# Gates of the mixture attention: one round of selection per quarter of the heads, each made in the quarter before it is needed

## Chip, cores and metric

The kernel runs on all 8 cores of one Trainium2 chip. Each core computes 8 of the 64 batch entries (256 of the 2048 tokens) and, in the first stage, work on the others that it needs itself. The metric is the device time of the slowest core in microseconds (us), the median of several runs.

## What is computed

The reference adds three blocks to `x` (64 x 32 tokens, 256 wide): cross attention over 257 context rows per entry, a random-feature attention with 16 heads, and a block with mixture-of-experts attention and a feed-forward part. The change lies in the third, in its gates:

```
def _gate(x, Wsel):
    s = sigmoid(einsum('bsd,hed->bhse', x, Wsel))    # 16 heads, 8 experts
    _, idx = top_k(s, 2)
    return s * one_hot(idx, 8).sum(-2)
gv = _gate(x, Wsel_v);  v = einsum('bsd,bhse,hedp->bhsp', x, gv, Wv)
...
go = _gate(x, Wsel_o);  out = einsum('bhsp,bhse,hepd->bsd', o, go, Wo)
```

So each token has, for each of 16 heads, one choice of two experts out of eight for the values and one for the output.

## The kernel before

`perceive` makes the first two blocks (about 500 us of the span), `mixture_attention` the MoE attention, `feed_forward` the rest. Every engine has its program written out by hand, in order, with semaphores between them.

`mixture_attention` treats the 16 heads in four quarters of four heads (`QUARTERS`, `QHEADS`), and in each quarter both of the core's token tiles of 128 (`OWN` = 2). That makes 32 head steps, numbered here n = 8 x quarter + 4 x tile + head. The loads of a step on TensorE, in its program's order: `project_v(n)` (6 matmuls of 512 columns, L1880), `sum_v(n-1)` (L1888, waits for VectorE's `v`), `turn_o(n-2)` (L1895, waits for GpSimd's `gated_o`), in the last head of a tile `score` for the next tile (16 matmuls of 32 columns, L1865), `project_out(n-3)` (12 matmuls of 256 columns, L1907), and in the first two heads of a quarter's second tile `project_qk` for the next quarter (12 matmuls, L1845).

VectorE does in each step: `gate_v` (a product L1747 and a sum over experts L1751), `split_o` (L1755), then `later_gates(n)` where there is work in it. In a quarter's first tile (not in quarter 0) it splits two of four output weights (`split_wo`, L1431), in the second tile two of four value weights of the next quarter (`split_wv`, L1426), and before the gates of heads 1 and 2 the products of the rotary embedding for the next quarter (`rope_products`, L1723). Between tiles come `softmax_front` and `softmax_back` (L1730 to L1741) and `update_src` (L1759).

GpSimd does `gate_o` (L1524), `rotate` (L1518), and the other splits of the weights (L1426, L1431, L1442). ScalarE copies out of PSUM and rounds.

The gates are 14 small VectorE steps and a last product, in the functions `sigmoids`, `find_best`, `lowest_of_best`, `take_out_first`, `keep_gates`. Their logits for all quarters are there before the quarters begin. Round 0 makes the gates of quarter 0 ahead of step 0, on 16 rows of 8 per partition (128 elements). Round 1 makes those of quarters 1 to 3 together, on 384 elements, in steps 1 to 7 of quarter 0; its reciprocal is cut in three pieces of 128 (L1682) in steps 1, 2 and 3. `gate_v` waits for the rounds:

```
dve.wait_ge(gates_ready, 1 if q == 0 else 2)
```

Of the kernel before, what the change touches and what calls it, by code (L numbers as in the profile page):

```python
# [22 lines left out]
OWN = TILES // CORES  # L23
# [1309 lines left out]
QHEADS = 4  # L1333
QUARTERS = HEADS // QHEADS
# [7 lines left out]
def mixture_attention(nc, io, g):  # L1342
# [5 lines left out]
    with ExitStack() as ctx:  # L1348
        def sb(name, shape, dt=F32):
            return ctx.enter_context(nc.sbuf_tensor(name, shape, dt))  # L1350
# [4 lines left out]
        def sem(name):  # L1355
            return g.sem(name)
# [17 lines left out]
        CHOICES = 2 * QHEADS  # L1374
        gate = sb("mo_gate", [P, QUARTERS, OWN, 2, QHEADS, EXPERTS])
        gate_exp = sb("mo_gate_exp", [P, QUARTERS, OWN, CHOICES * EXPERTS])
        round_quarters = (slice(0, 1), slice(1, QUARTERS))
        most = (QUARTERS - 1) * OWN * CHOICES
        gate_den, sigmoid, rest, equal, ranked, first_best, second_best = (
            sb("mo_" + n, [P, most, EXPERTS]) for n in ("gate_den", "sigmoid", "rest", "equal", "ranked", "first_best", "second_best"))  # L1380
        top = sb("mo_top", [P, most])
# [14 lines left out]
        gate_logits_ready, gate_exps_ready, gate_step_done, gates_ready = sem("mo_gate_logits_ready"), sem("mo_gate_exps_ready"), sem("mo_gate_step_done"), sem("mo_gates_ready")  # L1396
# [32 lines left out]
        def split_wo(engine, ops, q, h):  # L1429
            engine.wait_ge(wo_rounded, QHEADS * q + h + 1)  # L1430
            ops.tensor_tensor(wo_lo[:, h], wo_raw[:, h], wo_hi[:, h].bitcast(F32), ALU.subtract).then_inc(wo_split[h % 2], 1)  # L1431
# [219 lines left out]
        def _(dve):  # L1651
# [11 lines left out]
            def after(r, k):  # L1663
                dve.wait_ge(gate_step_done, STEPS * r + k)

            def of_round(r, z):
                return z[:, 0:OWN * CHOICES * (round_quarters[r].stop - round_quarters[r].start)]

            def spread_top(r):
                own = of_round(r, top)  # L1670
                return own.unsqueeze(2).to_broadcast([P, own.shape[1], EXPERTS])

            def sigmoids(r, quarters):

                first, last = quarters.start == round_quarters[r].start, quarters.stop == round_quarters[r].stop
                if first:
                    dve.wait_ge(gate_exps_ready, OWN)
                    nc.vector.tensor_scalar(of_round(r, gate_den), gate_exp[:, round_quarters[r]].rearrange("p q t (c e) -> p (q t c) e", e=EXPERTS),
                                            1.0, None, ALU.add).then_inc(gate_step_done, 1)
                after(r, 1)  # L1680
                part = slice(*(OWN * CHOICES * (q - round_quarters[r].start) for q in (quarters.start, quarters.stop)))
                ins = nc.vector.reciprocal(sigmoid[:, part], gate_den[:, part])  # L1682
                if last:
                    ins.then_inc(gate_step_done, 1)

            def find_best(r, k, values):
                after(r, k)
                nc.vector.tensor_reduce(of_round(r, top), of_round(r, values), AX_X, ALU.max).then_inc(gate_step_done, 1)
                after(r, k + 1)
                nc.vector.tensor_tensor(of_round(r, equal), of_round(r, values), spread_top(r), ALU.is_equal).then_inc(gate_step_done, 1)  # L1690

            def lowest_of_best(r, k, chosen):

                after(r, k)
                nc.vector.tensor_tensor(of_round(r, ranked), of_round(r, equal), rank[:, :].unsqueeze(1).to_broadcast(list(of_round(r, equal).shape)), ALU.mult).then_inc(gate_step_done, 1)
                after(r, k + 1)
                nc.vector.tensor_reduce(of_round(r, top), of_round(r, ranked), AX_X, ALU.max).then_inc(gate_step_done, 1)
                after(r, k + 2)
                nc.vector.tensor_tensor(of_round(r, chosen), of_round(r, ranked), spread_top(r), ALU.is_equal).then_inc(gate_step_done, 1)

            def take_out_first(r):
                after(r, 7)
                nc.vector.scalar_tensor_tensor(of_round(r, rest), of_round(r, first_best), -2.0, of_round(r, sigmoid), ALU.mult, ALU.add).then_inc(gate_step_done, 1)

            def keep_gates(r):
                after(r, 13)
                nc.vector.tensor_tensor(of_round(r, equal), of_round(r, first_best), of_round(r, second_best), ALU.add).then_inc(gate_step_done, 1)
                after(r, 14)
                nc.vector.tensor_tensor(gate[:, round_quarters[r]].rearrange("p q t s h e -> p (q t s h) e"), of_round(r, equal), of_round(r, sigmoid), ALU.mult).then_inc(gates_ready, 1)
# [6 lines left out]
            def rope_products(w, part):  # L1716
                if w + part > 0:
                    dve.wait_ge(qk_rotated, w + part)
                dve.wait_ge(qk_projected, w + part + 1)
                pair = [P, 2, 2, P]  # L1720
                both = qkbank[:, :].rearrange("p (s a t) -> p a s t", s=2, a=2)
                for to, rope in ((same, rope_same), (cross, rope_cross)):
                    ins = nc.vector.tensor_tensor(to[:, :, :].rearrange("p a (s t) -> p a s t", s=2), both,  # L1723
                                                  rope[:, :].rearrange("p (s t) -> p s t", s=2).unsqueeze(1).to_broadcast(pair), ALU.mult)
                ins.then_inc(qk_products, 1)
# [16 lines left out]

            def gate_v(u, h):
                n, q, t = QHEADS * u + h, u // OWN, u % OWN
                dve.wait_ge(gates_ready, 1 if q == 0 else 2)
                dve.wait_ge(v_projected, n + 1)
                nc.vector.tensor_tensor(gated_v[:, h % 2].rearrange("p (e d) -> p e d", e=EXPERTS),  # L1747
                                        vbank[h % 2][:, :].rearrange("p (e d) -> p e d", e=EXPERTS),
                                        gate[:, q, t, 0, h].unsqueeze(2).to_broadcast([P, EXPERTS, MOE_DIM]), ALU.mult).then_inc(v_gated, 1)
                dve.wait_ge(v_gated, n + 1)  # L1750
                nc.vector.tensor_reduce(v[:, h], gated_v[:, h % 2].rearrange("p (e d) -> p d e", e=EXPERTS), AX_X, ALU.add).then_inc(v_ready, 1)  # L1751

            def split_o(n, h):
                dve.wait_ge(o_rounded, n + 1)
                nc.vector.tensor_tensor(o_lo[:, h % 2], gbank[:, :], o_hi[:, h % 2].bitcast(F32), ALU.subtract).then_inc(o_split, 1)  # L1755
# [5 lines left out]
            def step(q, t, slot, first, last, final):  # L1761
                u = OWN * q + t
                par = slot % 2
                for h in range(QHEADS):
                    n = QHEADS * u + h
                    if par == 1 and h in (1, 2) and not final:
                        rope_products(u + 1, h - 1)
                    if h == 0:
                        softmax_back(u)
                    gate_v(u, h)  # L1770
                    if not (first and h < 2):
                        split_o(n - 2, h)
                    if q == 0:
                        later_gates(n)
                    if t == 0 and not first and h % 2 == 1:
                        split_wo(dve, nc.vector, q, h)
                    if h == 3 and not last:
                        softmax_front(u + 1)
                    if final and not last and h == QHEADS - 1:
                        split_ff_biases(dve)  # L1780
                    if h == 3 and not first:
                        update_src(u - 1, (u - 1) % OWN, 1 - par)
                    if t == OWN - 1 and not final and h % 2 == 1:
                        split_wv(dve, nc.vector, q + 1, h)

            def later_gates(n):

                if 0 < n < QUARTERS:
                    sigmoids(1, slice(n, n + 1))
                if n == 3:  # L1790
                    find_best(1, 2, sigmoid)
                if n == 4:
                    lowest_of_best(1, 4, first_best)
                if n == 5:
                    take_out_first(1)
                    find_best(1, 8, rest)
                if n == 6:
                    lowest_of_best(1, 10, second_best)
                if n == 7:
                    keep_gates(1)  # L1800

            inverse_deviation_vector(nc, dve, g, rstd_sems, g.moments_kept, OWN)
            for t in range(OWN):
# [521 lines left out]
```

## Time and profile before

| | |
|---|---|
| median of 3 runs | 717.44 us (717.18 to 717.59) |
| the profiled execution | 716.21 us |
| its span on the slowest core (core 3) | 714.4 us |
| spans of cores 0 to 7 | 714.2, 705.7, 703.3, 714.4, 713.6, 708.7, 710.8, 710.1 us |
| mean granted TensorE clock | 0.959 to 0.976 of full |
| busy, share of the span | TensorE 90%, VectorE 67%, ScalarE 59%, GpSimd 50% |

The span runs from the first to the last instruction of a core; the execution's own time is 1.8 us more. PE is TensorE, PEld its weight loads, DVE VectorE, ACT ScalarE, POOL GpSimd. Times in the rows are counted from the start of the span. A bracket behind a row is the idle time of the engine just before it and what ended it. On this core the steps 2 to 31 of `project_v` lie between 529.7 and 671.0 us.

### The profile page before, as it was taken

The page shows a single profiled execution, that of the slowest core. Times are in us where ns is not written, and L with a number is a line of the kernel's source. Part 1 is how long each engine was busy: PE and PEld are TensorE (multiplying, and loading weights), DVE is VectorE, ACT ScalarE, POOL GpSimd, SP SyncE. Part 2 cuts the span into 40 slices and gives each one's busy share as a digit, 9 for nine tenths or more (in the row PEclk, how much of TensorE's full clock was granted, in tenths as well). Part 3 has the DMA queues.
Part 4 walks back from the last instruction along what each step waited for, and adds up shares of the span by engine and source line. Part 5 has one row for each costly group of instructions (what it writes and reads, how often), then busy time and mean ns, then how long its engine had stood idle before and what let it go on. Part 6 is the DMA issues. An engine that isn't in the chain of part 4 may idle for free. (4 is left out here: it accounts for less than half of the span.)

```text
span 714.4 us, 22671 instructions; the slowest of 8 cores (703.3 to 714.4 us)
## 1 busy us (share of the span) xinstructions
PE 645.6 (90%) x9159; PEld 587.3 (82%) x9159; DVE 479.3 (67%) x1010; ACT 422.0 (59%) x951; POOL 359.0 (50%) x564
## 2 busy tenths in 40 slices
PE   2989999999999999999999999967689899999975
PEld 2879998899899899898989988855578889898864
DVE  2555676675675675676676665665498899989763
ACT  2757776776766767768767666524432555556420
POOL 5574465465464454475574552440283375757320
PEclk9999999999999999999999999976798899999998
DMA  6251222331332312212121210000751052521000
GB/s 170 79 104 48 65 76 71 84 87 49 94 84 50 96 40 64 58 48 58 49 65 40 57 43 11 8 1 2 219 195 60 30 177 90 173 64 60 1 1 15
DMA packets 42674, 49.77 MB, mean 70 GB/s; under 512 B 24326, under 2 KB 28106, under 8 KB 42572
## 3 DMA queue, kind: packets, MB, share of 16 engines
q1 hardware_dynamic: 42572, 48.33, 24.0%
q8 instruction: 74, 1.21, 0.7%
q14 instruction: 28, 0.23, 0.1%
HBM read 45.94 MB, written 0.33 MB: 65 GB/s over the span
## 5 line engine op out<-in xcount | busy, mean ns | idle before, releaser
L402 POOL TENSOR_TENSOR xa_ctx_lo<-xa_ctx_ring,xa_ctx_hi 128x516 fp32r<-128x516 f32 x64 | 82.4, 1288 | 98.1 <-ACT xa_ctx_hi L539 98.1
L565 ACT ACTIVATE xa_probs<-xa_score,xa_neg_max 128x257 f32<-128x257 f32 x256 | 102.9, 484 | 31.8 <-DVE xa_neg_max L736 31.8
L731 DVE SCALAR_TENSOR_TENSOR xa_kT_lo<-xa_kbank,xa_bk,xa_kT_hi 128x258 fp32r<-128x258 f32 x128 | 61.7, 484 | 52.6 <-ACT xa_kT_hi L552 49.7
L740 DVE COPY xa_probsT<-xa_ptrans 128x512 f32<-128x512 f32 x63 | 43.6, 692 | 71.6 <-PE xa_ptrans L1073 71.2
L1039 PE MATMUL xa_kbank<-xa_ctx_hi,xa_wk_hi 128*128 128x258 f32 x256 | 79.7, 311 | 7.8 <-issue 4.6
L552 ACT ACTIVATE xa_kT_hi<-xa_kbank,xa_bk 128x258 fp32r<-128x258 f32 x128 | 61.4, 482 | 41.2 <-PE xa_kbank L1039 40.6
L736 DVE TENSOR_REDUCE xa_neg_max<-xa_score 128x2 f32<-128x514 f32 x128 | 82.1, 683 | 0.2 <-PE xa_score L1065 0.2
L1052 PE MATMUL xa_vbank<-xa_wv_hi,xa_ctx_hi 128*128 128x256 f32 x256 | 77.2, 302 | 0.0
L1073 PE MATMUL xa_ptrans<-ident,xa_probs 128*128 128x128 f32 x508 | 76.1, 272 | 0.9 <-DVE xa_lk_lo L768 0.7
L1039 PE MATMUL xa_kbank<-xa_ctx_hi,xa_wk_lo 128*128 128x258 f32 x256 | 73.3, 286 | 0.0
L1039 PE MATMUL xa_kbank<-xa_ctx_lo,xa_wk_hi 128*128 128x258 f32 x256 | 73.2, 286 | 0.0
L1052 PE MATMUL xa_vbank<-xa_wv_hi,xa_ctx_lo 128*128 128x256 f32 x256 | 71.8, 281 | 0.0
L1052 PE MATMUL xa_vbank<-xa_wv_lo,xa_ctx_hi 128*128 128x256 f32 x256 | 71.7, 280 | 0.0
L1524 POOL TENSOR_TENSOR mo_gated_o<-mo_o,mo_gate 128x512 f32<-128x512 f32 x32 | 37.1, 1159 | 56.1 <-ACT mo_o L1594 56.1
L558 ACT ACTIVATE xa_v<-xa_vbank 128x512 f32<-128x512 f32 x64 | 38.2, 598 | 43.3 <-PE xa_vbank L1052 43.3
L1073 PEld LDWEIGHTS xa_ptrans<-ident,xa_probs 128*128 128x128 f32 x508 | 58.6, 140 | 1.2 <-issue 1.0
L1039 PEld LDWEIGHTS xa_kbank<-xa_ctx_hi,xa_wk_hi 128*128 128x128 f32 x256 | 49.3, 192 | 11.5 <-issue 9.8
L1086 PEld LDWEIGHTS xa_vbank<-xa_v,xa_probsT 128*32 128x32 f32 x4096 | 41.3, 110 | 12.0 <-issue 7.9
L1086 PE MATMUL xa_vbank<-xa_v,xa_probsT 128*32 128x17 f32 x4096 | 47.4, 186 | 2.7 <-issue 2.7
L1039 PEld LDWEIGHTS xa_kbank<-xa_ctx_lo,xa_wk_hi 128*128 128x128 f32 x256 | 49.7, 194 | 0.0
L1039 PEld LDWEIGHTS xa_kbank<-xa_ctx_hi,xa_wk_lo 128*128 128x128 f32 x256 | 49.4, 193 | 0.0
L427 POOL TENSOR_TENSOR xa_last_part<-xa_v_last_rows,xa_probs 128x68 f32<-128x68 f32 x64 | 20.1, 314 | 57.8 <-issue 47.9
(365 smaller groups left out, 1905.9 us busy)
## 6 DMA issues: line engine op xcount, KB each, us to landing
xa_ctx_ring<-in_ctxT SPq DMA_DIRECT2D x64, 258.0 KB, 2.9
mo_wv_raw<-in_mo_wv SPq DMA_DIRECT2D x16, 512.0 KB, 4.3
mo_wo_raw<-in_mo_wo SPq DMA_DIRECT2D x16, 512.0 KB, 4.5
xa_o_rows<-xa_o_part SPq DMA_DIRECT2D x248, 8.0 KB, 1.8
xa_v_last_rows<-v_last_dram SPq DMA_DIRECT2D x64, 34.0 KB
mo_wqk_raw<-in_mo_wqk SPq DMA_DIRECT2D x4, 512.0 KB, 5.1
mo_wv_raw<-in_ff_w SPq DMA_DIRECT2D x4, 512.0 KB
x<-in_x SPq DMA_DIRECT2D x14, 128.0 KB, 2.7
```

The lines of the kernel that those rows point to most:

```text
L402: nc.gpsimd.tensor_tensor(ctx_lo[:, n % CTX_PARTS], ctx_ring[:, n % BPT], ctx_hi[:, n % CTX_PARTS].bitcast(F32), ALU.subtract).then_inc(ct ...
L552: nc.scalar.activation(kT_hi[:, n % 2, c], kbank[c][:, 0:KEY_COLS], ACT.Identity, bias=bk[:, c:c + 1]).then_inc(k_rounded[c], 1)
L558: nc.scalar.activation(v[:, n % 2, :, :, 0:HEAD_DIM], vbank[:, :].rearrange("p (c h d) -> p c h d", c=CH, h=HEADS), ACT.Copy).then_inc(v_c ...
L565: nc.scalar.activation(probs[:, n % 2, gr], score[:, gr, 0:KEYS], ACT.Exp, bias=neg_max[:, gr:gr + 1]).then_inc(probs_ready, 1)
L731: nc.vector.scalar_tensor_tensor(kT_lo[:, n % 2, c], kbank[c][:, 0:KEY_COLS], bk[:, c:c + 1], kT_hi[:, n % 2, c].bitcast(F32), ALU.add, AL ...
L736: nc.vector.tensor_reduce(neg_max[:, 2 * c:2 * c + 2], score[:, 2 * c:2 * c + 2, 0:KEYS], AX_X, ALU.max, negate=True).then_inc(max_ready, 1)
L740: nc.vector.tensor_copy(probsT[:, 1], ptrans[:, :]).then_inc(pT_copied[1], 1)
L1039: ins = nc.tensor.matmul(kbank[c][:, 0:KEY_COLS], w[:, d, feats], part[:, n % CTX_PARTS, d], start=(k == 0), stop=(k == 5))
L1052: ins = nc.tensor.matmul(vbank[:, c * DIM:(c + 1) * DIM], part[:, n % CTX_PARTS, d, keys], w[:, d], start=(k == 0), stop=(k == 5))
L1073: ins = nc.tensor.transpose(area[:, (2 * kc + gr) * P:(2 * kc + gr + 1) * P], probs[:, n % 2, 2 * c + gr, kc * P:(kc + 1) * P], g.ident[:, :])
L1086: ins = nc.tensor.matmul(heads_out[rows, gr], probsT[:, gr // 2, 2 * kc + gr % 2, rows], v[:, n % 2, kc, GROUP_HEADS * gr + j], start=(kc ...
L1524: nc.gpsimd.tensor_tensor(gated_o[:, h % 2].rearrange("p (e d) -> p e d", e=EXPERTS), o[:, h].unsqueeze(1).to_broadcast([P, EXPERTS, MOE_D ...
```

## The change

Rounds 1, 2 and 3 now make one quarter each, on 128 elements. Round r is made in the steps of quarter r - 1: the sum and the whole reciprocal in its step 1, and the other parts in its steps 3 to 7, as before. Quarter 3 has none. The scratch tiles are a third as large, and `gate_v` waits for the round of its own quarter.

```
-        round_quarters = (slice(0, 1), slice(1, QUARTERS))
-        most = (QUARTERS - 1) * OWN * CHOICES
+        round_quarters = [slice(q, q + 1) for q in range(QUARTERS)]
+        most = OWN * CHOICES
...
-                dve.wait_ge(gates_ready, 1 if q == 0 else 2)
+                dve.wait_ge(gates_ready, q + 1)
...
-                    if q == 0:
-                        later_gates(n)
+                    later_gates(n)
...
             def later_gates(n):
 
-                if 0 < n < QUARTERS:
-                    sigmoids(1, slice(n, n + 1))
-                if n == 3:
-                    find_best(1, 2, sigmoid)
-                if n == 4:
-                    lowest_of_best(1, 4, first_best)
-                if n == 5:
-                    take_out_first(1)
-                    find_best(1, 8, rest)
-                if n == 6:
-                    lowest_of_best(1, 10, second_best)
-                if n == 7:
-                    keep_gates(1)
+                r, k = n // (OWN * QHEADS) + 1, n % (OWN * QHEADS)
+                if r == QUARTERS:
+                    return
+                if k == 1:
+                    sigmoids(r, round_quarters[r])
+                if k == 3:
+                    find_best(r, 2, sigmoid)
+                if k == 4:
+                    lowest_of_best(r, 4, first_best)
+                if k == 5:
+                    take_out_first(r)
+                    find_best(r, 8, rest)
+                if k == 6:
+                    lowest_of_best(r, 10, second_best)
+                if k == 7:
+                    keep_gates(r)
```

## Rows read from the trace of the kernel before

**Rows 1.** The page: busy time by engine, and the granted clock in 40 slices.

```profile
PE 645.6 (90%) x9159; PEld 587.3 (82%) x9159; DVE 479.3 (67%) x1010; ACT 422.0 (59%) x951; POOL 359.0 (50%) x564
...
PEclk9999999999999999999999999976798899999998
```

**Rows 2.** Windows, core 3: length, PE, PEld, DVE, ACT, POOL busy, PEclk, DMA.

```profile
529.74:565.99 36.25, 32.80 (x192) 29.61 (x191) 33.39 (x51) 14.00 (x32) 15.18 (x14) 0.83 0.21 69
565.99:602.90 36.91, 35.51 (x252) 32.47 (x252) 33.43 (x45) 20.54 (x43) 24.75 (x17) 0.98 0.39 129
602.90:640.40 37.50, 36.21 (x252) 33.45 (x252) 33.53 (x45) 20.77 (x43) 24.72 (x17) 0.95 0.34 113
...
535.46:540.57 5.11, 5.11 (x31) 5.11 (x29) 4.87 (x9) 0.66 (x2) 0.83 (x1) 0.59 0.33 106
...
576.90:583.70 6.80, 5.66 (x43) 4.94 (x41) 6.73 (x8) 2.74 (x6) 6.80 (x4) 1.00 0.47 158
```

**Rows 3.** PE's waits, core 3, 525 to 568 us: total, times, longest.

```profile
PE mo_obank L1888 <- DVE mo_v L1751: 2.3, 3, 1.4
PE mo_sbank L1871 <- DVE mo_att L1741: 1.1, 1, 1.1
PE mo_qkbank L1845 <- DVE mo_cross L1723: 0.6, 1, 0.6
PE mo_gbank L1895 <- POOL mo_gated_o L1524: 0.4, 1, 0.4
```

**Rows 4.** The same view for core 2, 520 to 600 us.

```profile
PE mo_sbank L1871 <- DVE mo_att L1741: 2.4, 2, 1.4
```

**Rows 5.** Timeline of DVE, core 3, up to the end of quarter 0.

```profile
521.14 0.28 DVE L1695 TENSOR_TENSOR mo_ranked<-mo_equal,mo_rank 128x128 f32<-128x128 f32 x1
...
531.01 0.62 DVE L1678 TENSOR_SCALAR mo_gate_den<-mo_gate_exp 128x384 f32<-128x384 f32 x1
531.67 0.95 DVE L1682 RECIPROCAL mo_sigmoid<-mo_gate_den 128x128 f32<-128x128 f32 x1
...
545.78 2.66 DVE L1695 TENSOR_TENSOR mo_ranked<-mo_equal,mo_rank 128x384 f32<-128x384 f32 x1
...
553.04 0.55 DVE L1703 SCALAR_TENSOR_TENSOR mo_rest<-mo_first_best,mo_sigmoid 128x384 f32<-128x384 f32 x1
...
556.43 0.68 DVE L1723 TENSOR_TENSOR mo_cross<-mo_qkbank,mo_rope_cross 128x512 f32<-128x512 f32 x1
```

**Rows 6.** Timeline of POOL, core 3, quarters 0 and 1.

```profile
530.38 1.04 POOL L1524 TENSOR_TENSOR mo_gated_o<-mo_o,mo_gate 128x512 f32<-128x512 f32 x1 [0.47 <-ACT mo_o L1594]
...
545.62 2.40 POOL L1426 TENSOR_TENSOR mo_wv_lo<-mo_wv_raw,mo_wv_hi 128x1024 fp32r<-128x1024 f32 x1
...
574.13 2.39 POOL L1431 TENSOR_TENSOR mo_wo_lo<-mo_wo_raw,mo_wo_hi 128x1024 fp32r<-128x1024 f32 x1
576.48 2.02 POOL L1524 TENSOR_TENSOR mo_gated_o<-mo_o,mo_gate 128x512 f32<-128x512 f32 x1
...
588.25 2.41 POOL L1426 TENSOR_TENSOR mo_wv_lo<-mo_wv_raw,mo_wv_hi 128x1024 fp32r<-128x1024 f32 x1
```

**Rows 7.** Timeline of DVE, core 3, quarter 1.

```profile
574.17 3.42 DVE L1431 TENSOR_TENSOR mo_wo_lo<-mo_wo_raw,mo_wo_hi 128x1024 fp32r<-128x1024 f32 x1
...
582.07 3.17 DVE L1431 TENSOR_TENSOR mo_wo_lo<-mo_wo_raw,mo_wo_hi 128x1024 fp32r<-128x1024 f32 x1
...
595.27 0.69 DVE L1723 TENSOR_TENSOR mo_same<-mo_qkbank,mo_rope_same 128x512 f32<-128x512 f32 x1 [0.63 <-POOL mo_qk L1518]
```

**Rows 8.** Timeline of PE, core 3: places where it waits.

```profile
558.84 0.43 PE L1888 MATMUL mo_obank<-mo_v,mo_attT 128*128 128x64 f32 x2 [1.41 <-DVE mo_v L1751]
559.66 0.66 PE L1895 MATMUL mo_gbank<-ident,mo_gated_o 128*128 128x128 f32 x4 [0.38 <-POOL mo_gated_o L1524]
...
579.34 0.43 PE L1888 MATMUL mo_obank<-mo_v,mo_attT 128*128 128x64 f32 x2 [0.89 <-DVE mo_v L1751]
...
599.14 0.66 PE L1895 MATMUL mo_gbank<-ident,mo_gated_o 128*128 128x128 f32 x4 [0.16 <-POOL mo_gated_o L1524]
```

## The prediction

> **What bounds the kernel now.** I read the page first, then the windows of the three quarters that the change touches, then TensorE's waits in them, and last the timelines of VectorE, GpSimd and TensorE side by side. TensorE is busy 90% of the span, and the granted clock sags from slice 28 on, where the mixture attention lies [rows 1]. In the windows the quarters 0, 1 and 2 last 36.3, 36.9 and 37.5 us on core 3, with TensorE busy 32.8, 35.5 and 36.2 us and VectorE 33.4 to 33.5 us in each [rows 2]. Two things should be seen. VectorE's busy time is within a few us of the length of all three quarters, so it has little room. And quarter 0 is given only 0.83 of the clock, against 0.98 and 0.95. One such stretch is 535.46 to 540.57 us, where the clock is 0.59, mostly the lower of its two levels, 1.2 GHz. It follows a score phase and a wait of TensorE.
>
> TensorE waits in quarter 0 for VectorE's v (2.3 us in 3 waits, the longest 1.4), for the attention weights (1.1, ahead of step 2), for the rope products (0.6) and for GpSimd's gated o (0.4) [rows 3]. The last two of that list, and the 1.4 us, come from the later round: it stands ahead of the rope products and gates of steps 5, 6 and 7. In quarter 1 TensorE waits for v once, 0.89 us in step 11 [rows 8], because the DVE split of step 9 took 3.42 us [rows 7].
>
> That split shows the second mechanism. The same operation on GpSimd started 0.04 us ahead of it, at 574.13, and ended at 576.52; VectorE's ended at 577.59, some 1.1 us later. GpSimd's next product then took 2.02 us instead of 1.04 [rows 6, 7]. The two run one after the other. So it is at 545.78 too: an operation of the gate round took 2.66 us, issued 0.16 us behind GpSimd's split, which ended at 548.02 [rows 5, 6].
>
> **What the change removes in quarter 0.** On 384 elements a gate step takes 0.55 us, on 128 elements 0.28 [rows 5]; the reciprocal is 0.95 per 128 either way. Operations of a chain start about 0.03 us behind each other's end, less at places.
> - Step 1: the sum falls from 0.62 to about 0.23 (taken from 0.62 by the same ratio and a little more), -0.4. Steps 2 and 3 lose a reciprocal each, 0.9 x 2, and step 3 another 0.5. TensorE's wait for v of step 2 (0.76 of the 2.3 us) shrinks by the 0.4 that stands ahead of it; the rest of these 2.7 us makes the attention weights of tile 1 early and is hidden behind TensorE. Gain 0.4.
> - Step 4: the blocked operation stays blocked behind GpSimd's split, but the three of the group end 0.8 us earlier. The wait for the rope products, 0.6, goes. Gain 0.6.
> - Steps 5 and 6 lose 0.8 each. The wait of step 7, 1.41 + 0.38 = 1.79 us [rows 8], shrinks by the 1.6 of steps 4 and 5, less the 0.6 by which TensorE comes earlier itself. Gain 1.0.
> - On a core whose clock did not fall, as core 2, TensorE waited once more, 1.4 us for the attention weights at step 8 [rows 4]; the 0.8 of step 6 and 0.5 of step 7 remove it. Core 3 did not have this wait, since its slow matmuls hid it. Gain 1.3 there, 0 on core 3.
>
> Quarter 0: -2.0 us on core 3, -3.3 on a core like 2.
>
> **What it adds in quarters 1 and 2.** There the round is new work: 0.23 + 0.95 + 12 x 0.3, about 4.8 us without blocking, on 33.4 us.
> - Step 9 (and 17): the sum and the reciprocal now stand between `split_o` and the split of 3.42 us. If the sum is not blocked by GpSimd, both are done by 575.4, inside the time in which the split was waiting anyway, and the cost is 0.1. If it is blocked, it runs at 576.5, the reciprocal behind it, and the split ends at 578.9 instead of 577.6: 1.3 us, all of it on TensorE's wait for v in step 11. The nearest row is the sum of 384 elements: 0.62 us, issued at 531.01 while GpSimd's product of 530.38 was running until 531.42 [rows 5, 6]; it ended 0.21 us behind it. An unblocked one should be nearer 0.5. I take blocked, 1.3, and keep 0.1 as the low end.
> - Step 11: 0.5 us ahead of the split of 3.17 us [rows 7], one of its operations behind GpSimd. It moves the attention weights by 0.3 to 0.8; TensorE, 1.3 late by then, does not notice. Alone it would cost 0.3.
> - Step 12: the three operations on one-hot rows start at about 589 to 590, behind GpSimd's split of 588.25 to 590.66 [rows 6], as in quarter 0. The rope products follow at about 592.3 and not 589.2. TensorE needs them at 593.5, shifted as it is: 0. Without the shift of step 9 it would wait 0.4.
> - Step 13: 0.8 us, then the split and the second rope products. These ended at 596.5, after 0.63 us of waiting for GpSimd's rotation [rows 7]. Now they end at 593.5 (the first ones) + 1.7 (gate) + 0.6 (split o) + 0.8 + 1.2 (split) + 1.2 = 599.0. In quarter 0 GpSimd's gated o was there 2.55 us behind the end of the rope products, 557.11 to 559.66 [rows 5, 8]; so turn_o starts at 601.5. It started at 599.14 with 0.16 us of wait [rows 8], and with TensorE 1.2 later would start at 600.2. Cost 1.0 to 1.3; I take 1.0.
> - Steps 14 and 15 (0.8 and 0.5) lie ahead of the attention weights, which TensorE then needs no earlier than they come: 0.
>
> So each of quarters 1 and 2 has +1.3 - 0.1 + 1.0 = +2.2 us with the sum blocked, and 0.3 + 0.4 + 1.0 = +1.7 without. TensorE, ScalarE, GpSimd and the DMA queue have the same instructions as before; they come late only as VectorE does. The wait of `gate_v` for its round costs nothing, as all of a round is earlier on the same engine.
>
> The rule that speaks against the change is in the Trainium skill, "SBUF — State Buffer", section "SBUF: two separate sides": the port pair of VectorE and GpSimd is an exclusive lock, also against a VectorE operation that reads one tensor through both ports. With "VectorE: DVE Perf Modes", section on the perf-mode tier table, which puts a 32-bit `tensor_scalar` at double rate, the sum of the gates would be such a one. By this rule the step costs 1.3 us, without it 0.1; the row of 0.62 us speaks for the rule.
>
> **The clock.** Core 3 loses clock at two places of quarter 0 and at one of quarter 2. 0.17 of 36.3 us is 6 us not granted (at half level twice that in time), and none at the wait of 1.1 us in step 11 of quarter 1, where it stayed 1.00 [rows 2]. The places are those where the score phase and a wait of about 1 us meet. The change makes the waits at steps 3 and 7 shorter (1.0 to 0.6, 1.8 to 0.8), and those at 11 and 19 (1.1 to 2.4) and 15 and 23 (0.2 to 1.2) longer. I see no sign to prefer either side by much, and the slowest of eight cores is likely to meet about as many as now. I put +0.3 us on it, and the large remainder into the range.
>
> **The sum.** -2.0 + 2.2 + 2.2 + 0.3 = +2.7 us on core 3; a core like 2 gets +1.4. The slowest core decides, and the other slow ones have less lost clock in quarter 0, so I take +2.5. The profiled execution took 716.2 (span 714.4 and 1.8 around it) and would take 718.7. The runs' median stands 1.2 above it: 717.44 + 2.5 = 719.9.
>
> **Rivals.** No change from now can be told within 0.2%, 1.4 us, 716.0 to 718.9.
> - A, as summed: 717.4 to 722.4. Chance 0.45, of which 0.04 falls in the band of no change.
> - B, the clock turns against it: TensorE's longer waits in steps 11, 15, 19, 23 each cost a stretch like that of 535.46 [rows 2], where 0.41 of 5.1 us, 2.1 us, was not granted. Two more on the slowest core, on top of A, give +5 to +8, 722 to 725. For it: VectorE is at its limit in both quarters. Against it: the clock stood at step 11. Chance 0.18.
> - C, the sum is not blocked: -2.0 + 1.7 + 1.7 = +1.4 at most, and nearer 0 on cores like 2 (-3.3 + 3.4): 716.4 to 718.8. Chance 0.13.
> - D, faster: quarter 0 was the only one at 0.83, since VectorE's overload made TensorE wait at steps 3 and 7. With waits of 0.6 and 0.8 the clock stays at its upper level there, which is worth up to 6 us less what it had hidden (1.3): 4 us. It decides as soon as the slowest cores keep the clock in steps 3 and 7 and don't lose it in 11 or 15. -2.0 - 4 + 3.4 to 4.4 = -2.6 to -1.6: 714.8 to 716.0. For it: a wait of 1.1 us at step 11 left the clock alone. Chance 0.24.
>
> The Trainium skill, "TensorE: Matmul & The Clock Gate", section "HAM oscillation", tells of a matmul engine that falls to half clock again and again because each pause makes the next stretch cold. The 0.59 behind the score phase agrees. By that B or D follows, according to where the pauses go.
>
> Faster: 0.24 (D). Same: 0.04 + 0.13 = 0.17. Slower: 0.41 + 0.18 = 0.59. The range for 8 in 10 leaves out the far ends of B and D: 714.8 to 725.
>
> **What would show it.** In the trace after: the wait of step 7 in quarter 0 under 1 us, and none for the rope products; the sum of step 9 near 2.5 us long, behind GpSimd's split, and TensorE's wait for v in steps 11 and 19 near 2.2; in steps 12 and 20 an operation of the gates of about 1.5 to 2.4 us; waits of 1 us in steps 15 and 23. VectorE's busy time in quarter 0 falls by 6 us and rises by 5 or more in the next two. I am wrong if the sum is 0.23 us long there, or if the granted clock of the three windows moves more than the waits do.

## The result: slower by 1.0 to 1.2%, more than the sum of the likeliest case

| | before | after |
|---|---|---|
| median | 717.31 us (4 runs) | 723.18 us (4 runs, 723.01 to 726.65) |
| ratio to before, 95% interval | | 1.0097 [1.0064, 1.0129] |
| the same ratio measured again (e10) | | 1.0121 [1.0105, 1.0136] |
| span of the slowest core in the profile | 714.4 (core 3) | 721.5 (core 4) |

The windows of quarters 0, 1 and 2 on the slowest core after the change, in the columns of [rows 2] (length; PE, PEld, DVE, ACT, POOL busy; granted clock; DMA):

```profile
528.67:560.90 32.23, 30.33 (x191) 27.49 (x191) 28.67 (x49) 13.97 (x32) 14.87 (x14) 0.88 0.22 74
560.90:605.53 44.63, 41.52 (x251) 38.00 (x251) 38.75 (x60) 20.95 (x43) 23.80 (x17) 0.84 0.32 107
605.53:648.06 42.53, 39.43 (x251) 36.03 (x251) 36.70 (x56) 20.62 (x42) 23.82 (x17) 0.89 0.31 100
```

Against [rows 2], quarter 0 is 4.0 us shorter, quarters 1 and 2 are 7.7 and 5.0 us longer: 110.7 us became 119.4, +8.7. What lies ahead (1.1 us earlier) and behind (73.4 us and not 74.0) makes +7.1 of it in the span. The same rows give two parts of the 8.7 us. The time in which TensorE is not busy went from 3.5 + 1.4 + 1.3 = 6.1 us to 1.9 + 3.1 + 3.1 = 8.1, so +2.0. The clock not granted (length times one minus the clock) went from 6.2 + 0.7 + 1.9 = 8.8 us to 3.9 + 7.1 + 4.7 = 15.7, so +6.9.

These are the slowest core of one execution each, core 3 and core 4. As a mean of all 8 cores the quarters went from 33.4, 37.8 and 37.8 us to 30.0, 41.0 and 42.2, which is +4.1 us: TensorE's idle time rose from 6.5 to 8.2 us, and the clock not granted (half of the time at the lower level, in the table below) from 6.2 to 8.0.

Where the waits went shows in TensorE's waits, in quarter 0 and then in quarters 1 and 2 of the same core (total, times, longest):

```profile
PE mo_obank L1890 <- DVE mo_v L1751: 1.4, 3, 0.7
PE mo_gbank L1897 <- POOL mo_gated_o L1524: 0.4, 1, 0.4
PE mo_gbank L1897 <- DVE mo_o_lo L1755: 0.3, 1, 0.3
...
PE mo_obank L1890 <- DVE mo_v L1751: 5.0, 4, 1.9
PE mo_gbank L1897 <- POOL mo_gated_o L1524: 0.7, 2, 0.4
PE mo_gbank L1897 <- DVE mo_o_lo L1755: 0.5, 2, 0.3
```

In quarter 0 the wait for the rope products of [rows 3] is gone and the longest wait for v fell from 1.4 to 0.7. In quarters 1 and 2 there are four waits for v, the longest 1.9 us where [rows 8] had 0.89. Its cause stands in the timelines of VectorE and GpSimd at step 9 and at step 12, here one after the other (start, length):

```profile
569.79 2.42 DVE L1678 TENSOR_SCALAR mo_gate_den<-mo_gate_exp 128x128 f32<-128x128 f32 x1
572.25 0.95 DVE L1682 RECIPROCAL mo_sigmoid<-mo_gate_den 128x128 f32<-128x128 f32 x1
573.12 1.16 DVE L1431 TENSOR_TENSOR mo_wo_lo<-mo_wo_raw,mo_wo_hi 128x1024 fp32r<-128x1024 f32 x1
...
587.52 2.39 DVE L1695 TENSOR_TENSOR mo_ranked<-mo_equal,mo_rank 128x128 f32<-128x128 f32 x1
```

```profile
569.75 2.39 POOL L1431 TENSOR_TENSOR mo_wo_lo<-mo_wo_raw,mo_wo_hi 128x1024 fp32r<-128x1024 f32 x1
...
587.37 2.40 POOL L1426 TENSOR_TENSOR mo_wv_lo<-mo_wv_raw,mo_wv_hi 128x1024 fp32r<-128x1024 f32 x1
```

The sum of the gates was issued 0.04 us behind GpSimd's split and took 2.42 us; the reciprocal follows, and only then the split, which in [rows 7] sat out GpSimd's split by itself. In step 12 an operation of the same round (L1695, 0.28 us long where nothing holds it, [rows 5]) was issued 0.15 us behind a split and took 2.39 us. TensorE's side of it, at steps 11 and 15, and a window over the score phase of step 11:

```profile
576.00 0.43 PE L1890 MATMUL mo_obank<-mo_v,mo_attT 128*128 128x64 f32 x2 [1.88 <-DVE mo_v L1751]
576.69 0.63 PE L1897 MATMUL mo_gbank<-ident,mo_gated_o 128*128 128x128 f32 x4 [0.26 <-DVE mo_o_lo L1755]
577.16 3.39 PE L1867 MATMUL mo_sbank<-mo_qk,mo_q_heads 128*128 128x32 f32 x16
...
599.01 0.43 PE L1890 MATMUL mo_obank<-mo_v,mo_attT 128*128 128x64 f32 x2 [0.61 <-DVE mo_v L1751]
599.81 0.66 PE L1897 MATMUL mo_gbank<-ident,mo_gated_o 128*128 128x128 f32 x4 [0.36 <-POOL mo_gated_o L1524]
```

```profile
576.00:580.00 4.00, 3.74 (x21) 3.63 (x21) 3.93 (x6) 0.82 (x2) 3.71 (x3) 0.65 0.34 122
580.00:586.80 6.80, 6.80 (x38) 6.43 (x38) 4.56 (x10) 1.97 (x4) 0.56 (x2) 0.70 0.65 222
586.80:590.00 3.20, 3.20 (x24) 2.93 (x24) 3.17 (x4) 1.14 (x4) 2.97 (x2) 1.00 0.05 20
```

A wait of 2.1 us (1.88 + 0.26), a score phase of 16 small matmuls, and the granted clock is 0.65 and 0.70 in the two windows of together 10.8 us. That is 0.35 x 4.00 / 0.5 + 0.30 x 6.80 / 0.5 = 6.9 us at the lower level of 1.2 GHz. On core 3 of the kernel before, the same place had 1.00 [rows 2].

Taken from TensorE's timeline of each of the 8 cores, step by step, for all kernels of this study: the median over the cores of TensorE's idle time in a step, and the mean over the cores of the length of steps 2 to 23 and of the time in them at the lower clock level.

| kernel | 3 | 5 | 7 | 8 | 11, 19 | 15, 23 | 16, 24 | steps 2 to 23, us | at lower level, us |
|---|---|---|---|---|---|---|---|---|---|
| before | 1.0 | 0.6 | 1.8 | 0.0 | 1.0, 1.1 | 0.2 | 0.0 | 109.1 | 12.4 |
| changed | 0.9 | 0.0 | 1.0 | 0.2 | 1.8, 2.0 | 1.0 | 0.1, 0.2 | 113.2 | 15.9 |
| changed, again (e10) | 0.9 | 0.0 | 1.0 | 0.3 | 1.8, 2.1 | 1.0 | 0.0, 0.1 | 115.2 | 20.8 |
| e1 | 0.9 | 0.0 | 1.0 | 0.0 | 2.1 | 0.9, 1.0 | 0.0, 0.2 | 118.3 | 28.5 |
| e2 | 1.1 | 0.0 | 1.0 | 0.2 | 0.8 | 1.0 | 0.3, 0.0 | 109.9 | 9.5 |
| e3 | 0.3 | 0.0 | 0.4 | 0.3 | 0.3 | 0.4 | 0.3 | 107.8 | 2.4 |
| e4 | 0.4 | 1.0 | 0.5 | 1.4 | 0.2, 0.3 | 0.2 | 0.0 | 105.6 | 1.3 |
| e5 | 0.4 | 0.5 | 0.5 | 0.5 | 0.2, 0.3 | 0.2 | 0.0 | 105.9 | 1.7 |
| e6 | 1.0 | 0.0 | 0.3 | 0.8 | 0.8 | 0.3 | 0.8 | 105.2 | 3.8 |
| e7 | 0.8 | 0.0 | 0.0 | 0.7 | 0.3 | 0.3 | 0.8 | 104.2 | 0.4 |
| e8 | 0.9 | 0.0 | 1.0 | 0.3 | 0.3 | 1.0 | 0.2, 0.0 | 111.2 | 10.5 |
| e9 | 0.9 | 0.0 | 0.3 | 0.8 | 1.8 | 0.3 | 0.8 | 110.4 | 12.8 |

In e3, e4, e5, e7 and e8 transposes fill waits, so their idle time is smaller than the wait itself. Each row is one execution; the two of the changed kernel (15.9 and 20.8 us) show how much the lower level varies between executions.

Where the lower level begins, as the number of the 8 cores on which it does so in that step:

| kernel | 3 | 7 | 11 | 15 | 19 | 23 | any other of 2 to 23 |
|---|---|---|---|---|---|---|---|
| before | 5 | 6 | 2 | 0 | 7 | 0 | 0 |
| changed | 4 | 2 | 5 | 4 | 7 | 3 | 0 |
| changed, again (e10) | 3 | 1 | 8 | 7 | 8 | 4 | 0 |

Each of these steps has a score phase behind its wait. In steps 3 and 7, where the waits got shorter, the time at the lower level fell from 7.2 to 3.0 us per core; in 11 and 19 it rose from 5.1 to 9.0, and in 15 and 23 from nothing to about 4.

### The profile page after: what moved, and what is told of

Read it like the earlier page. It is cut to its first block and busy times, and to the rows that moved or that the text cites. A ratio compares the mean times of both kernels' runs of the same rounds, so it can differ in the third digit from the quotient of the medians.

```text
span 721.5 us, 22699 instructions; the slowest of 8 cores (707.6 to 721.5 us)
## 1 busy us (share of the span) xinstructions
PE 652.7 (90%) x9159; PEld 593.3 (82%) x9159; DVE 484.9 (67%) x1038; ACT 421.5 (58%) x951; POOL 356.5 (49%) x564
## 3 DMA queue, kind: packets, MB, share of 16 engines
q8 instruction: 74, 1.21, 0.7%
## 5 line engine op out<-in xcount | busy, mean ns | idle before, releaser
L1524 POOL TENSOR_TENSOR mo_gated_o<-mo_o,mo_gate 128x512 f32<-128x512 f32 x32 | 34.6, 1082 | 63.9 <-ACT mo_o L1594 63.8
L1052 PEld LDWEIGHTS xa_vbank<-xa_wv_lo,xa_ctx_hi 128*128 128x128 f32 x256 | 48.3, 189 | 0.0
```

Of the source, the lines that this page charges most:

```text
L1052: ins = nc.tensor.matmul(vbank[:, c * DIM:(c + 1) * DIM], part[:, n % CTX_PARTS, d, keys], w[:, d], start=(k == 0), stop=(k == 5))
L1524: nc.gpsimd.tensor_tensor(gated_o[:, h % 2].rearrange("p (e d) -> p e d", e=EXPERTS), o[:, h].unsqueeze(1).to_broadcast([P, EXPERTS, MOE_D ...
```

## The experiments

Ratios are those of each kernel to the kernel before, run in turns on the same chip, with a 95% interval. e1 to e4 ran on one chip, e5 to e10 on another. In us they are given as the ratio times 717.4.

### Is it the blocked sum, and what blocks it: e1 and e2

Edit of e1, on the changed kernel:

```
-     ..., 1.0, None, ALU.add).then_inc(gate_step_done, 1)
+     ..., g.ones[:, 0:1], None, ALU.add).then_inc(gate_step_done, 1)
```

> The changed kernel with one operand altered: the sum of the gates (1 + exp) adds a column of ones held in SBUF instead of the constant 1.0. Theory 1 (the sum with a constant reads its tensor through both ports and so has to wait for GpSimd's split): with the operand from memory it does not, the sum of steps 9 and 17 takes about 0.3 us instead of 2.4, the reciprocal is hidden in the time in which the split waits anyway, TensorE's wait in steps 11 and 19 falls from 1.8 to 2.1 us to about 1.1, and the time by 2 to 3 us against the changed kernel (723.2), to 720 to 721. Theory 2 (the lock catches any form of the sum, or it is the amount of work that counts): the sum stays at 2.4 us, time 723.

Measured: 1.0136 [1.0093, 1.0178], 727.2 us, which the intervals do not set apart from the changed kernel itself (1.0097 and 1.0121). The sum of step 9, and GpSimd beside it:

```profile
571.34 2.42 DVE L1678 TENSOR_SCALAR mo_gate_den<-mo_gate_exp,ones 128x128 f32<-128x128 f32 x1
573.79 0.95 DVE L1682 RECIPROCAL mo_sigmoid<-mo_gate_den 128x128 f32<-128x128 f32 x1
574.66 1.16 DVE L1431 TENSOR_TENSOR mo_wo_lo<-mo_wo_raw,mo_wo_hi 128x1024 fp32r<-128x1024 f32 x1
```

```profile
571.29 2.39 POOL L1431 TENSOR_TENSOR mo_wo_lo<-mo_wo_raw,mo_wo_hi 128x1024 fp32r<-128x1024 f32 x1
```

It waits like the other form. Unblocked (round 0) this form took 0.29 us against 0.23 with the constant, so it does run differently, and still it is caught. Theory 1 missed: it said that the sum waits because it reads its tensor through both ports, and would not wait in this form. That the sum is blocked stands; by which of its accesses is not shown.

Edit of e2, on the changed kernel (the tile `gate_den` keeps all three rounds, the count of `after` is adapted):

```
+                if r < 2:
+                    made = slice(0, 1) if r == 0 else slice(1, QUARTERS)
...
+                    nc.vector.tensor_scalar(gate_den[:, 0:rows], gate_exp[:, made]..., 1.0, None, ALU.add)...
+                nc.vector.reciprocal(sigmoid[:, :], gate_den[:, own]).then_inc(gate_step_done, 1)
```

> The changed kernel with the sums of all three later quarters made at once in step 1 of quarter 0 (384 elements, as before the change); the reciprocals and the rest stay one round per quarter. Theory 1: steps 9 and 17 then have only a reciprocal ahead of the split, which waits for GpSimd anyway; waits of steps 11 and 19 back to about 1.1 us; quarter 0 pays 0.3 us; 720 to 721.5. Theory 2 (amount of work): the wait falls by no more than the sum's own 0.2 us, 722.5 to 723.5.

Measured: 1.0029 [0.9996, 1.0062], 719.5 us, against 1.0097 and 1.0121. The waits in steps 11 and 19 fell from 1.8 and 2.0 to 0.8 us, a little further than the expected 1.1. The reciprocal ran beside GpSimd's split without a delay; the split behind it waited, and then GpSimd's product had to wait (2.02 us):

```profile
569.51 0.94 DVE L1684 RECIPROCAL mo_sigmoid<-mo_gate_den 128x128 f32<-128x128 f32 x1
570.37 2.56 DVE L1432 TENSOR_TENSOR mo_wo_lo<-mo_wo_raw,mo_wo_hi 128x1024 fp32r<-128x1024 f32 x1
```

```profile
569.46 2.39 POOL L1432 TENSOR_TENSOR mo_wo_lo<-mo_wo_raw,mo_wo_hi 128x1024 fp32r<-128x1024 f32 x1
571.81 2.02 POOL L1525 TENSOR_TENSOR mo_gated_o<-mo_o,mo_gate 128x512 f32<-128x512 f32 x1
```

So the same reciprocal costs 0.95 us of VectorE's chain behind a blocked sum and nothing ahead of a blocked split. An operation of 0.2 us, moved, took 1.0 us or more off each of two waits. The time fell by 5 to 6.5 us, much more than 2 x 1.0. The lower level went with it, to 9.5 us per core against 15.9 and 20.8, which is 3.2 to 5.7 us of clock not granted.

### Is it the clock: e3, e4, e8, e5

Edit of e3 on the changed kernel, and with other numbers of e4 on the kernel before. `keep_warm` makes idle transposes of TensorE; their results go into a half of a PSUM bank that nothing else uses:

```
+WARM_TURNS_WAIT = {3: 6, 7: 6, 11: 14, 15: 6, 19: 14, 23: 6}      # e4: {3: 6, 7: 12, 11: 8, 19: 8}
...
+                    if n in WARM_TURNS_WAIT:
+                        keep_warm(nc, g, outbank[par][:, DIM:], WARM_TURNS_WAIT[n])
                     if not (first and h == 0):
                         sum_v(n - 1, (h - 1) % QHEADS)
```

> The changed kernel with idle transposes of TensorE ahead of its waits for v in steps 3, 7, 11, 15, 19, 23 (6, 6, 14, 6, 14, 6 of them, into an unused half of a PSUM bank; nothing is left out). Clock theory (more than half of the +5.9 us is TensorE at its lower level behind the longer waits): the lower level vanishes from the three quarters, all cores come within 2 us of each other there, and the time falls by 4 us or more, to 719 or less. Rival (the waits of the gates' work are the whole cost): no gain, 723 to 724.

> The kernel before with the same kind of transposes ahead of its waits in steps 3, 7, 11, 19 (6, 12, 8, 8). With e3 it compares the two schedules with the clock held up. Clock theory: 713 or less against 717.3, and e3 minus e4 is the cost of the waits alone, 1 to 2.5 us. Rival: no gain, and e3 minus e4 stays near 5.9 us.

Measured: e3 0.9983 [0.9963, 1.0003], 716.2 us; e4 0.9965 [0.9929, 1.0000], 714.9 us. Transposes whose results nobody uses took 1.1 to 1.4% off the changed kernel, clear of the intervals, and 0.35% off the kernel before, whose interval just reaches 1. Against the expectations, e3 has its 4 us and more, and e4 misses its 713. The three quarters on the slowest cores, e3 and then e4, in the columns of [rows 2]:

```profile
531.32:560.21 28.89, 28.25 (x203) 25.68 (x203) 26.91 (x44) 13.74 (x31) 14.94 (x14) 1.00 0.27 83
560.21:599.26 39.05, 37.94 (x272) 34.48 (x271) 38.16 (x59) 20.60 (x43) 23.91 (x17) 1.00 0.39 122
599.26:638.29 39.03, 37.94 (x272) 34.49 (x271) 38.18 (x59) 20.59 (x43) 23.90 (x17) 1.00 0.35 109
```

```profile
524.44:555.44 31.00, 29.10 (x210) 26.30 (x210) 29.97 (x45) 13.43 (x31) 15.46 (x14) 1.00 0.24 76
555.44:593.36 37.92, 35.92 (x261) 32.98 (x260) 36.31 (x51) 20.50 (x44) 24.82 (x17) 1.00 0.37 126
593.36:630.92 37.56, 37.12 (x260) 34.29 (x260) 33.57 (x45) 20.75 (x43) 24.73 (x17) 0.95 0.34 113
```

The clock theory holds for the changed kernel, and its rival (no gain) falls: the lower level fell from 15.9 us per core (20.8 in e10) to 2.4, and from 12.4 to 1.3. With the clock held up, the changed schedule is 2.1 us better in quarter 0 (28.89 against 31.00 on these two cores, 29.1 against 31.2 as a mean of all) and worse behind it; over the three quarters it is 107.8 - 105.6 = 2.2 us worse as a mean of all cores. In the whole time the two differ by 0.2%, 1.3 us, with an uncertainty of about 0.4%, 3 us, by their intervals. So of 7.0 to 8.7 us of loss the waits as such make about 2, and most of the rest goes with the clock behind them. How the rest divides further is not shown.

e8 is e3 with only two of the six places:

```
+WARM_TURNS_WAIT = {11: 14, 19: 14}
```

> The changed kernel with transposes only ahead of its two long waits, 14 each in steps 11 and 19. If the lost clock of the changed kernel begins at those two (theory), most of the gain of e3 is there: 718 to 719.5 against 717.0 for e3 and 723.2 without. If each wait of 1 us in steps 3, 7, 15, 23 is as likely to lower the clock (rival): 720 to 722.

Measured: 1.0030 [1.0008, 1.0053], 719.5 us: at the edge of the theory's figure. From the changed kernel's 1.0097 and 1.0121 to e3's 0.9983 the two long waits bring 59 to 66% of the gain, the four waits of 1 us the rest. The lower level is still on for 10.5 us per core. Neither theory holds alone: waits of 1 us in front of a score phase cost clock too (in e8 the lower level begins on 5 cores at step 3, on 3 at step 15 and on 5 at step 23).

e5 has e4's transposes and more, in steps 5, 8 and 28:

```
+WARM_TURNS_WAIT = {3: 6, 5: 5, 7: 12, 11: 8, 19: 8}
+WARM_TURNS_STEP = {2: 8, 7: 16}      # ahead of turn_att(u), into qkbank
```

> The kernel before with the transposes of e4 and more of them where its remaining waits are: 5 in step 5, 8 and 16 ahead of the turn of the attention weights in steps 8 and 28. Clock theory: e4 left little lower-level time inside the quarters and 1.3 us of it in quarter 3; this takes the rest, 0 to 1.5 us less than e4 (714.5). Rival (the clock is already up where it matters): no gain over e4, or a loss by the transposes themselves of up to 1 us.

Measured: 0.9968 [0.9948, 0.9987], 715.1 us: no gain over e4 that can be told. The lower level in quarter 3 went from 1.3 us to 0, which is worth at most 0.7 us and can't be seen against intervals of 0.2 to 0.4%.

### What makes the wait of step 15: e6 and e9

Edit of e6, on e2; e9 has the same edit on the changed kernel, with the sums left as they were:

```
-                if k == 4:
-                    lowest_of_best(r, 4, first_best)
                 if k == 5:
+                    lowest_of_best(r, 4, first_best)
+                if k == 6:
                     take_out_first(r)
                     find_best(r, 8, rest)
-                if k == 6:
-                    lowest_of_best(r, 10, second_best)
                 if k == 7:
+                    lowest_of_best(r, 10, second_best)
                     keep_gates(r)
```

> e2 with the group of three operations of step 12 (4 of each quarter) put off to step 13, that of 13 to 14 and that of 14 to 15, so that none stands ahead of the first rope products behind GpSimd's split. If the wait of 1.0 us in steps 7, 15 and 23 comes from that blocked operation and the group behind it (theory), it falls to 0.2 to 0.4 us there, and the waits for the attention weights in steps 8, 16 and 24 rise from 0.25 to 0.8 to 1.1: together 0 to 1 us less than e2. If it comes from the amount of VectorE's work ahead of step 15 alone (rival), it stays near 1.0 us less the 0.3 or so of one group that leaves.

> The changed kernel with only the later places of e6 (the groups of steps 12, 13, 14 put off by one), each round with its own sum in step 9 and 17 as changed. If the two causes add (theory), waits of 1.8 to 2.1 us in steps 11 and 19 stay, those of 15 and 23 fall to 0.3, and the time lies between the changed kernel (ratio 1.010) and e6 (0.994), at 0.999 to 1.004. If the blocked sum alone set the loss (rival), it stays at 1.008 or more.

Measured: e6 0.9943 [0.9922, 0.9964], 713.3 us; e9 1.0018 [0.9996, 1.0040], 718.7 us. Waits of steps 7, 15 and 23 fell from 1.0 to 0.3 us in both, those for the attention weights rose to 0.8 us. In quarter 1 of e6, TensorE's waits at steps 15 and 16:

```profile
592.38 0.66 PE L1896 MATMUL mo_gbank<-ident,mo_gated_o 128*128 128x128 f32 x4 [0.33 <-POOL mo_gated_o L1525]
600.14 0.33 PE L1872 MATMUL mo_sbank<-ident,mo_att 128*128 128x128 f32 x1 [0.80 <-DVE mo_att L1741]
```

TensorE's idle time over the three quarters fell by 1.1 us (7.0 to 5.9), and yet e6 is 0.9% faster than e2 (719.5 to 713.3), beyond the 0 to 1 us of the expectation. The waits left the score phases, and the lower level went from 9.5 to 3.8 us per core. It begins on no core in steps 7, 8, 15, 16, 23 or 24. From the changed kernel to e9 it is 0.8 to 1.0%. The two causes add: the sums alone (e2), the places alone (e9), both (e6) give 1.003, 1.002, 0.994 from 1.010 to 1.012. The rival that the sum alone set the loss falls.

### The best version: e7

On e6: the first maximum behind the reciprocal in step 9, and 6 transposes in steps 3, 7, 11, 19.

```
+                if k == 1:
+                    best_value(r, 2, sigmoid)
                 if k == 3:
-                    find_best(r, 2, sigmoid)
+                    mark_best(r, 2, sigmoid)
+WARM_TURNS_WAIT = {3: 6, 7: 6, 11: 6, 19: 6}
```

> e6 with the first maximum of a round moved into step 9 (1 of each quarter), behind the reciprocal, where VectorE waits for GpSimd anyway, and with 6 transposes of TensorE ahead of its waits in steps 3, 7, 11 and 19. Theory: the waits that are left are 2 us in quarter 0 and 1.5 to 2 us in each of 1 and 2, lower-level time under 2 us per core, 713 to 716, level with e4 (714.5). Rival (the round in quarters 1 and 2 costs its work whatever its place): 717 as e3.

Measured: 0.9922 [0.9891, 0.9952], 711.8 us, below both kernels and a little below the expected range. From e6 (0.9943) the intervals do not set it apart. The maximum is hidden beside GpSimd's split of 564.13, as the reciprocal is:

```profile
564.18 0.94 DVE L1685 RECIPROCAL mo_sigmoid<-mo_gate_den 128x128 f32<-128x128 f32 x1
565.16 0.29 DVE L1693 TENSOR_REDUCE mo_top<-mo_sigmoid 128x16 f32<-128x128 f32 x1
565.36 2.24 DVE L1433 TENSOR_TENSOR mo_wo_lo<-mo_wo_raw,mo_wo_hi 128x1024 fp32r<-128x1024 f32 x1
```

```profile
564.13 2.39 POOL L1433 TENSOR_TENSOR mo_wo_lo<-mo_wo_raw,mo_wo_hi 128x1024 fp32r<-128x1024 f32 x1
```

So making the round quarter by quarter is not bad in itself, with the sums of all quarters still made at once in quarter 0 as in e2. Placed beside GpSimd's splits and behind the rope products it beats the one round of before, in e6 without any transpose (0.9943 [0.9922, 0.9964]).

### The change itself, measured again: e10

No edit.

> The changed kernel itself once more, on the same chip as e9 and with more runs, since the first ratio had only four. Expected: 1.007 to 1.012; if under 1.004, part of the loss was that measurement's.

Measured: 1.0121 [1.0105, 1.0136], 726.1 us. The loss is no accident of the first four runs.

## Why the prediction came out as it did

The direction was right and the time, 723.2, lies in the range of 714.8 to 725. The likeliest case, A with +2.5 us (717.4 to 722.4), is not what happened. Rival B is, which had 0.18: the clock turned against the change. The measured loss is 2.3 times the forecast in the first runs (5.9 us of medians) and more by the ratios (7.0 and 8.7 us). That the time fell into the range is in part luck: e10's 726.1 lies above it. The prediction also named a sign by which it would be wrong, that the granted clock of the three windows moves more than the waits do. That sign came: +6.9 against +2.0 us on the slowest cores.

**Quarter 0.** Named gains 0.4, 0.6 and 1.0 us. The wait for rope products went from 0.6 to nothing, as forecast. The wait of step 7 fell from 1.8 to 1.0 instead of 0.8. Step 3 kept 0.9 of 1.0 where 0.6 was forecast: the small sum of step 1 took 0.48 us and not 0.23 on core 0, where it met GpSimd's product. In all -1.5 us where -2.0 stood, a small miss. The wait at step 8 of cores like 2 fell from 1.4 to 0.2 us (forecast: gone).

**Step 9.** Right, with its cause in one point wrong. The sum took 2.42 us behind GpSimd's split (forecast near 2.5), and the wait of step 11 is 1.8 us on six cores and 2.1 on two, that of step 19 1.8 on four and 2.1 on four (forecast 2.4 with both parts, near 2.2 for v). Taking the sum away (e2) gave 1.0 us of wait back, where 1.3 stood in the sum. The prediction leaned on a rule of the Trainium skill, "SBUF — State Buffer", section "SBUF: two separate sides", by which a one-tensor operation is caught in its mode with both ports. The 2.42 us of the sum with a constant agree with it. By e1 the form with a column operand is caught as well, at 2.42 us, though it runs at another speed where it is free (0.29 us and not 0.23); what exactly either form claims was not settled here. The rows of reciprocal and maximum, 0.94 and 0.29 us beside a running split, are the ones that are not caught.

**Steps 12 to 15.** Right in mechanism: 2.39 us at step 12, no wait for the rope products, and 1.0 us at steps 15 and 23 (forecast 1.2). e6 and e9 confirm that this wait comes from the group in step 12 and the order behind it.

**The sum without the clock.** Forecast +2.4 us on core 3 and +1.1 on cores like 2. With the clock held up it was +2.2 us in the three quarters (e3 against e4, mean of all cores), and +1.3 in the time, give or take 3. As far as that can tell, this part was right.

**The clock.** This is the term that failed: +0.3 us stood in the sum. On the slowest cores of the two profiles it is +6.9 us, as a mean of all cores +1.8 in the first execution and +4.2 in e10's (half of 20.8 - 12.4). By time, e3 gets 8 to 10 us back from the changed kernel with idle transposes, against 2.5 for the kernel before, so that 5 to 7 us of the loss go with the clock.

The prediction named the places, where a score phase and a wait of about 1 us meet, but judged the clock from core 3 alone. It had one row in which a wait of 1.1 us left the clock at 1.00, at step 11, and three places where it fell, and took this for even odds. The other cores of the same trace spoke against it: at step 11 the clock fell on two of the four cores with a wait of 1.1 us, and at step 19, with the same wait, on seven of eight. So waits of about 1 us in front of a score phase cost clock already before, and the change made new ones in steps 15 and 23. The price of rival B was too small as well: 2.1 us for a stretch was read from 535.46 to 540.57, but the stretch went on (0.78 in the next window), and 6.8 us at the lower level are 3.4 us not granted:

```profile
540.57:546.73 6.16, 6.16 (x38) 5.58 (x38) 4.01 (x7) 3.05 (x8) 2.12 (x2) 0.78 0.00 0
```

Rival D's half of the story happened too: with shorter waits in steps 3 and 7 the lower level there fell from 7.2 to 3.0 us per core. It was outweighed by the 8 us that came in steps 11 to 23.

What counts by these runs is the wait together with the score phase behind it. With 1.8 to 2.1 us in front of it, the lower level came on in 5 of 8 cores at step 11 and in 7 of 8 at step 19; with 1.0 us, in 4 and 3 of 8 at steps 15 and 23; with 0.2 us, as before the change, in none. Waits of 0.8 us in steps 8, 16 and 24 (e6) and of 1.4 us in step 8 (e4), which come behind a score phase and not in front of one, were followed by it on no core. For longer waits this does not hold: behind the 2.1 us of step 28, which come behind a score phase too, it began on 6 of 8 cores before the change, though on none in e6 and e9. Why is open.

**VectorE's busy time.** Forecast -6 us in quarter 0 and +5 or more in the next two; measured 33.4 to 28.7, 33.4 to 38.8, and 33.5 to 36.7 us, so -4.7, +5.3 and +3.2. The two splits got shorter by the waiting that the round now does in their place: 3.42 us became 1.16 in step 9, 3.17 became 1.21 in step 11.

The Trainium skill's picture in "TensorE: Matmul & The Clock Gate", section "HAM oscillation", is of a matmul engine that each pause throws back to half clock. Core 4 after the change agrees in the main: of its six waits of 0.9 to 2.1 us in front of score phases, five were followed by a stretch at half clock, and that of step 23 was not. The section's remedy is to order the work so that the engine has no such pauses; e3 fills them instead, and the three windows of its slowest core have 1.00.

## What to carry to other kernels

Moving work on a side engine is priced by where it meets two things: an operation of GpSimd that blocks it, and a phase of TensorE behind which the granted clock falls (here the score phase, 16 matmuls of 32 columns). Put operations that can't be blocked (here reciprocal and reduction) into the time in which a blocked one waits anyway, and put what must delay TensorE by a microsecond or less where its matmuls are large, not in front of small ones. Where the granted clock dips behind short waits, fill the waits with idle transposes first, and compare schedules only then: here it turned a difference of 7 to 9 us into one of 1.3, give or take 3.

## What the runs showed that was not expected

- Idle transposes (52 in e3, 34 in e4) ahead of waits of up to 1.9 us made the changed kernel 1.1 to 1.4% faster and the kernel before 0.35% (0 to 0.7 by the interval).
- A sum of 128 elements per partition with a column operand takes 0.29 us free and 2.42 us behind a GpSimd split of 2.39 us, like the one with a constant (0.23 and 2.42). Reciprocal (0.94 us) and maximum (0.29 us) run beside the same split at full speed.
- Two schedules whose waits differ by 1.1 us, e2 and e6 (7.0 and 5.9 us of TensorE's idle time per core in steps 2 to 23), differ by 0.9% in time, 6 us. One has its waits in front of the score phases: 9.5 against 3.8 us at the lower level.
